# Attention kernel of a gated block: which step of the key loop multiplies by the values

## The chip, the cores and the metric

The kernel runs on the eight cores of one Trainium2 chip. Each core takes two of the sixteen batch entries and works alone; nothing is exchanged between cores. The metric is the device time in microseconds of the slowest core, and lower is better. Every time of the profile below is from one profiled execution, on its slowest core, core 6.

## The reference

The block has two parts, each added to its input through a gate:

```python
x = x + tanh(g_xattn[0]) * cross_attention(layernorm(x), ctx)        # x (16, 256, 128), ctx (16, 1601, 128)
x = x + tanh(g_ffn[0])   * experts(layernorm(x))

# cross_attention: 16 query heads, 4 key heads, head size 64, rotary positions on Q and K
scores = einsum("bhqd,bhkd->bhqk", Q, K) / 8 + rel_pos_bias[:, |q - k| clipped]
attn   = softmax(where(mask, scores, -1e9))
out    = einsum("bhqk,bhkd->bhqd", attn, V)  @ Wo

# experts: 8 experts of hidden size 512, the best 2 per token
h = gelu(einsum("td,ndh->tnh", x, w1) + b1);  y = einsum("tnh,nhd->tnd", h, w2) + b2
out = sum over the 2 best experts of weight * y
```

The change concerns the product `attn @ V` alone.

## The kernel before

A core has 2 batch entries with 4 key heads each, so 8 **units** (0 to 7), one per pair of batch entry and key head. A unit holds 4 query heads of 256 queries, 1024 query columns in all, and 1601 keys in 13 tiles of 128 keys (the last has 65). The loop over the units and the 13 **steps** of each (0 to 12) is lines 1001 to 1044 on TensorE; the other engines have loops over the same units and steps. The order of work on each engine is the order of the program text. Semaphores tie the engines together, and nothing is planned at run time.

What one key tile t of a unit goes through:

- **Scores** (`scores`, lines 834 and 839): TensorE writes keys by queries into one of two PSUM tiles, in four 512-column fp16 matmuls, two of a high part (L834) and two of a low part (L839). In step t it computes the scores of tile t + 1. It first waits until the exponentials of tile t - 1 are done, since that PSUM tile is the one it writes into.
- **Bias** (L1159): VectorE adds the position bias, for the first five key tiles only.
- **Exponentials** (L597): ScalarE reads the PSUM tile and writes `E`, a ring of four tiles (`ERING = 4`). Before it writes tile n, it waits for the product with the values of tile n - 4 (semaphore `pv_ps`) and for the sum of tile n - 4.
- **Sum** (L464, L469): GpSimd adds `E` into `esum`, which gives the softmax denominator. In unit 7 VectorE takes tiles 5, 7, 9, 11 and 12 of it (L1270, L1274), and both parts are read by the last denominator.
- **Values' product** (`times_v`, L859): TensorE multiplies `E` of a tile by V and adds into the PSUM bank `op`. It is four instructions over 512 columns in fp32, with weights of 64 columns: two go to the upper half of the output partitions and two to the lower. It waits for the exponentials of its tile.

The values' product of tile t - 1 is issued late in step t, after the scores of tile t + 1. Step 12 is the exception: it starts with the product of tile 11. The product of tile 12 comes in step 0 of the next unit, or after the first expert matmuls where the unit is the last.

Beside these, a step of a unit has work for the **following** unit and for the one **before**. `chunk` (L805) computes 32 score chunks whose row maxima VectorE takes (L1134, L1137), two or four in each of steps 0 to 9; steps 10 to 12 have none. `turn_maxima` (L816) in step 10 transposes the maxima, VectorE writes them as one row (L1151), and SyncE copies the row to the queries of the following unit (`max_row`, L333). `prep_round` (L755 to L757) projects and rotates keys and queries of a later pair of units, in some steps. `denominator` (L875) in step 4 and `out_proj` (L886) in step 11 (step 10 of unit 7) finish the unit before. Unit 7 has no following unit, and so no chunks.

After unit 7 the experts run (`up`, L755 to L757 again, and `down`, L949). Ahead of them come `up(0)`, the last values' product, `up(1)` and the denominator of unit 7 (L875), whose reciprocal VectorE takes (L1280).

Elements that the steps below touch: `times_v` (L850 to L861), `scores` (L818), `out_proj` (L879), `turn_maxima` (L813), the wait of the exponentials (L583 to L597), `normalise` (L494), `chunk_low` (L500) and the expert-weight steps `W_STEPS` (L94), which put two conversions on ScalarE (L655, L657) and a subtraction on GpSimd (L500) into steps 1, 4, 8 and 10 of unit 7.

Of the kernel before, what the change touches and what calls it, by code (L numbers as in the profile page):

```python
# [27 lines left out]
KT = (S2 + 127) // 128  # L28
# [42 lines left out]


FILLERS = {"round 5": 7, "round 6": 3, "queries": 4, "chunk": 1, "maxima": 3, "turned": 2, "values": 4}


AHEAD = 3
# [23 lines left out]
def rows(t):  # L100

    return min(128, S2 - t * 128)
# [7 lines left out]
def last_step(u, t):  # L110
    return divmod(u * KT + t - 1, KT)


def at_once(u, t):

    return u == 0 and t + 1 < NEAR
# [7 lines left out]
def flamingo_block(nc, x, ctxT, mask, g_x, g_f, wq, wk, wv, wo2, bias_f, bias_far, gateT, w1, b1T, w2, b2,  # L124
# [8 lines left out]
    with ctx:  # L133
# [610 lines left out]
        def _(pe):  # L744
            frees = {}

            def take(bk, *read_out):

                if bk in frees:
                    pe.wait_ge(*frees[bk])  # L750
                frees[bk] = read_out
# [39 lines left out]
            def chunk(v, i):  # L791

                g = v % HKV
                if v == 0 and i % (QT * NCH) == 0:
                    pe.wait_ge(s["direct_up"], 3 + i // (QT * NCH))
                if i == 0:
                    if v:
                        pe.wait_ge(s["k1_in"], copied(v // 2 + 1))
                        pe.wait_ge(s["q1_in"], copied(v // 2 + 1))
                    pe.wait_ge(s["row_in"], 32 * max(v // 2 + 1, 2))  # L800
                hq, c = divmod(i, NCH)
                k0, n, _ = CHUNKS[c]
                bk = maxima_bank(v, i)
                take(bk, s["pa_max"], PA * v + i + 1)
                pe.matmul(bank[bk][:, 0:n], Q1[0:MROW + 1, g, hq * 128:(hq + 1) * 128], K1[0:MROW + 1, g, k0:k0 + n],  # L805
                          start=True, stop=True).then_inc(s["pa_ps"], 1)

            def filler(place, bk):

                for _ in range(FILLERS[place]):  # L810
                    pe.matmul(bank[bk][:, 0:128], ones[:, :], ones[:, :], start=True, stop=True)

            def turn_maxima(v):  # L813
                take("mp", s["mT_sb"], v + 1)
                pe.wait_ge(s["pm_red"], v + 1)
                pe.transpose(mp[0:G * QT, 0:128], mred[:, :], ident[:, :]).then_inc(s["mt_ps"], 1)  # L816

            def scores(u, t, hf, high):  # L818

                n, r, g = KT * u + t, rows(t), u % HKV
                first = bool(high) == (t > 0)
                if hf == 0 and first:
                    if n < 2:
                        pe.wait_ge(s["pa_max"], PA)
                    else:
                        pe.wait_ge(s["e_up"], n - 1)
                cols, k = slice(hf * 512, hf * 512 + 512), slice(t * 128, t * 128 + r)
                o = stp[n % 2][0:r, cols]  # L830
                if high:
                    if t == 0 and hf == 0:
                        pe.wait_ge(s["max_in"], 16 * (u + 1))
                    last = pe.matmul(o, K1[0:XROW + 1, g, k], Q1[0:XROW + 1, g, cols], start=first, stop=not first)  # L834
                else:
                    if t == 0 and hf == 0:
                        pe.wait_ge(s["k2_in"], 64 * (u // 2 + 1))
                        pe.wait_ge(s["q2_in"], 64 * (u // 2 + 1))
                    last = pe.matmul(o, K2[:, g, k], Q2[:, g, cols], start=first, stop=not first)  # L839
                if not first and hf == 1:  # L840
                    last.then_inc(s["st_ps"], 1)
                elif not first and t == 0:
                    last.then_inc(s["st_half"], 1)

            def first_scores(u):
                for high in (0, 1):
                    for hf in range(2):
                        scores(u, 0, hf, high)

            def times_v(u, t):  # L850
                n, r, b, g = KT * u + t, rows(t), u // HKV, u % HKV
                pe.wait_ge(s["e_up"], n + 1)
                if t == 0:
                    take("op", s["o_sb"], u + 1)
                    pe.wait_ge(s["v_sb"], VROUNDS * (b + 1) if u else V_FIRST)
                if n == 2 * V_FIRST:
                    pe.wait_ge(s["v_sb"], VROUNDS)
                for hf in range(2):
                    last = pe.matmul(op[hf * D:hf * D + D, :], V[0:r, b, t, g * D:(g + 1) * D],  # L859
                                     E[0:r, n % ERING, hf * 512:hf * 512 + 512], start=(t == 0), stop=(t == KT - 1))  # L860
                last.then_inc(s["pv_ps"], 1)  # L861

            def denominator(u):

                take("mp", s["rden_up"], 2 * u + 1)
                parts = (u % 2,)
                if u < UNITS - 1:
                    pe.wait_ge(s["sum_up"], (KT - 1) * (u + 1))
                else:
                    pe.wait_ge(s["sum_up"], (KT - 1) * u + pool_sums(u, KT - 1))  # L870
                    pe.wait_ge(s["sum_dve"], len(DVE_SUMS) - 1)
                    parts = (u % 2, (u + 1) % 2)
                for i in parts:
                    for hf in range(2):
                        last = pe.matmul(mp[hf * D:hf * D + D, :], ones[:, 0:D], esum[:, i, hf * 512:hf * 512 + 512],  # L875
                                         start=(i == parts[0]), stop=(i == parts[-1]))
                last.then_inc(s["den_ps"], 1)

            def out_proj(u):  # L879
                take("mp", s["y_up"], u + 1)  # L880
                pe.wait_ge(s["on_up"], u + 1)
                if u == 0:
                    pe.wait_ge(s["const_in"], 16 * N_CONST)
                for q in range(QT):
                    for hh in range(2):
                        last = pe.matmul(mp[:, q * 128:(q + 1) * 128],  # L886
                                         onorm[:, hh * M + q * 128:hh * M + (q + 1) * 128],
                                         wo_sb[:, u % HKV * 2 + hh, :], start=(hh == 0), stop=(hh == 1))
                last.then_inc(s["wo_ps"], 1)
# [111 lines left out]
            for u in range(UNITS):  # L1001
                following = u + 1 < UNITS
                for t in range(KT):

                    chunks = list(range(PA_FROM[t], PA_FROM[t + 1])) if following else []
                    if t == KT - 1:
                        times_v(u, t - 1)
                    if t + 1 < KT:

                        for hf in range(2):  # L1010
                            if hf < len(chunks):
                                chunk(u + 1, chunks[hf])
                            scores(u, t + 1, hf, 1)
                            if t + 1 < NEAR:
                                scores(u, t + 1, hf, 0)
                        if t + 1 >= NEAR:
                            for hf in range(2):
                                scores(u, t + 1, hf, 0)
                    elif following:
                        first_scores(u + 1)  # L1020
                    if t == 4 and u:
                        denominator(u - 1)
                    if (u, t) in PREP and at_once(u, t):
                        prep_round(*PREP[u, t], "mp")
                    for i in chunks[2:]:
                        chunk(u + 1, i)
                    if t == OUT_STEP[u] and u:
                        out_proj(u - 1)
                    if KT * u + t and t < KT - 1:
                        times_v(*last_step(u, t))  # L1030
                    if t == 10 and following:
                        turn_maxima(u + 1)
                    if (u, t) in PREP and not at_once(u, t):
                        prep_round(*PREP[u, t], "mp")
                    if (u, t) == (0, 0):
                        pe.wait_ge(s["rope_mul"], ROUNDS + AHEAD)
                        filler("values", "op")
                        values(0, V_FIRST, "mp")
                    if (u, t) in V_STEPS:
                        values(1, V_STEPS[u, t], "mp")  # L1040
                    if u == FRONT_UNIT and t == 5:
                        turn_tokens(0)
                    if u == FRONT_UNIT and t == 7:
                        gate_logits(0)
# [438 lines left out]
```

## Time and profile before

| what | value |
|---|---|
| time, median of 3 runs | 404.56 us (404.27 to 404.64) |
| time of the profiled execution | 408.8 us |
| its span on the slowest core (core 6) | 407.0 us |
| spans of the other cores | 400.0 to 403.2 us |
| busy share of the span, core 6 | TensorE 93%, VectorE 69%, GpSimd 69%, ScalarE 48% |
| instructions with a record | 6055 |

A unit takes some 30 to 40 us, so units 0 to 7 fill about 290 of the 407 us. The start of the kernel (loads, projections, the first maxima) ends near 57 us, and the expert part begins near 346 us. In the profile PE is TensorE, PEld its weight loads, DVE VectorE, ACT ScalarE, POOL GpSimd and SP SyncE. A line number says which program line issued an instruction.

### The profile page before, as it was taken

The page shows a single profiled execution, that of the slowest core. Times are in us where ns is not written, and L with a number is a line of the kernel's source. Part 1 is how long each engine was busy: PE and PEld are TensorE (multiplying, and loading weights), DVE is VectorE, ACT ScalarE, POOL GpSimd, SP SyncE. Part 2 cuts the span into 40 slices and gives each one's busy share as a digit, 9 for nine tenths or more (in the row PEclk, how much of TensorE's full clock was granted, in tenths as well). Part 3 has the DMA queues.
Part 4 walks back from the last instruction along what each step waited for, and adds up shares of the span by engine and source line. Part 5 has one row for each costly group of instructions (what it writes and reads, how often), then busy time and mean ns, then how long its engine had stood idle before and what let it go on. Part 6 is the DMA issues. An engine that isn't in the chain of part 4 may idle for free.

```text
span 407.0 us, 6055 instructions; the slowest of 8 cores (400.0 to 407.0 us)
## 1 busy us (share of the span) xinstructions
PE 379.0 (93%) x2094; PEld 183.2 (45%) x2094; DVE 281.8 (69%) x700; ACT 195.3 (48%) x274; POOL 282.5 (69%) x142
## 2 busy tenths in 40 slices
PE   0678879999999999999999999999999999989997
PEld 0565653332334334443443333333233323679996
DVE  6886979777786969386959695774967526873422
ACT  4361324345533453464336444533574587867541
POOL 9264048987999898859697987999699899610000
PEclk9996999999999999999999999999999999999999
DMA  6988740525400360304003606403200101000000
GB/s 161 229 186 168 188 136 0 140 98 119 155 1 2 81 196 0 79 2 155 2 1 88 191 0 182 154 3 98 110 0 2 52 0 54 1 2 2 13 2 14
DMA packets 13526, 31.18 MB, mean 77 GB/s; under 512 B 2052, under 2 KB 3342, under 8 KB 13496
## 3 DMA queue, kind: packets, MB, share of 16 engines
q1 hardware_dynamic: 13496, 30.80, 27.7%
q8 instruction: 17, 0.28, 0.3%
q14 instruction: 13, 0.11, 0.1%
HBM read 22.72 MB, written 0.33 MB: 57 GB/s over the span
## 4 chain that ended last, share of the span: by engine, by line
PE 81%; DVE 7%; DMA 7%; SPq 2%; issue 1%; ACT 1%; DVEq 0%
PE op L859 25%; PE pa L805 11%; PE st L834 11%; PE st L839 10%; PE pa L949 6%; DMA WB<-bias_rel 3%; PE mp L755 3%; DMA bias_rel<-E 3%; PE mp L875 2%; PE mp L756 2%; PE mp L757 2%; DVE pm L1137 2%; PE st L755 2%; DVE st L1159 2%; PE mp L886 2%; PE st L757 2%
## 5 line engine op out<-in xcount | busy, mean ns | idle before, releaser
L469 POOL TENSOR_TENSOR esum<-esum,E 128x1024 f32<-128x1024 f32 (+1 forms) x83 | 197.4, 2378 | 18.9 <-ACT E L597 11.1
L597 ACT ACTIVATE E<-st 128x1024 f32<-128x1024 f32 (+1 forms) x104 | 106.1, 1022 | 147.9 <-PE st L839 74.3
L859 PE MATMUL op<-E,V 128*64 128x512 f32 (+1 forms) x416 | 110.9, 616 | 0.0
L1137 DVE TENSOR_REDUCE pm<-pa 128x1 f32<-128x481 f32 x112 | 68.4, 650 | 10.0 <-PE pa L805 8.6
L834 PE MATMUL st<-Q,K 66*128 66x512 f16 (+1 forms) x208 | 73.3, 381 | 2.0 <-DMA Q<-mT 1.4
L805 PE MATMUL pa<-K,Q 65*128 65x320 f16 x224 | 73.5, 337 | 0.9 <-issue 0.4
L839 PE MATMUL st<-Q,K 128*128 128x512 f16 (+1 forms) x208 | 67.3, 379 | 0.0
L1134 DVE CUSTOM_DVE_ANT_0 junk<-pa,WB 128x320 f32<-128x320 f32 x112 | 50.8, 488 | 21.2 <-PE pa L805 19.6
L1159 DVE SCALAR_TENSOR_TENSOR st<-WB,anyb,st 128x512 f32<-128x512 f32 (+1 forms) x48 | 48.0, 1017 | 17.6 <-PE st L834 15.2
L805 PEld LDWEIGHTS pa<-K,Q 65*128 65x128 f16 x224 | 21.2, 97 | 63.7 <-DVE pm L1134 34.4
L859 PEld LDWEIGHTS op<-E,V 128*64 128x64 f32 (+1 forms) x416 | 21.2, 135 | 33.7 <-issue 28.4
L666 ACT ACTIVATE arena<-st,b_sb 128x256 f32<-128x256 f32 x64 | 25.1, 477 | 15.7 <-PE st L757 15.7
L464 POOL TENSOR_TENSOR esum<-E 128x1024 f32<-128x1024 f32 x8 | 18.9, 2361 | 18.4 <-ACT E L597 18.4
L949 PE MATMUL pa<-arena 128*128 128x128 f32 x256 | 30.9, 275 | 0.0
L834 PEld LDWEIGHTS st<-Q,K 66*128 66x128 f16 (+1 forms) x208 | 19.6, 99 | 25.1 <-ACT E L597 9.7
L839 PEld LDWEIGHTS st<-Q,K 128*128 128x128 f16 (+1 forms) x208 | 20.0, 99 | 21.7 <-issue 4.9
L949 PEld LDWEIGHTS pa<-arena 128*128 128x128 f32 x256 | 29.7, 192 | 0.1
L1307 DVE SCALAR_TENSOR_TENSOR X<-pa,wsel,X 128x128 f32<-128x128 f32 x32 | 9.8, 346 | 26.2 <-PE pa L949 26.1
L452 POOL TENSOR_TENSOR arena<-arena 128x256 f32<-128x256 f32 (+1 forms) x14 | 9.8, 724 | 11.7 <-DVE arena L1102 11.7
L755 PE MATMUL st<-xnT,arena 128*128 128x256 f16 x64 | 17.5, 273 | 0.0
L756 PE MATMUL st<-xnT,arena 128*128 128x256 f16 x64 | 17.5, 273 | 0.0
L757 PE MATMUL st<-xnT,arena 128*128 128x256 f16 x64 | 17.5, 273 | 0.0
(169 smaller groups left out, 488.7 us busy)
## 6 DMA issues: line engine op xcount, KB each, us to landing
WB<-bias_rel SPq DMA_DIRECT2D x8, 1536.0 KB, 7.2
K<-arena SPq DMA_DIRECT2D x23, 200.1 KB, 3.8
Q<-arena SPq DMA_DIRECT2D x23, 128.0 KB, 2.3
stage<-in_w SPq DMA_DIRECT2D x4, 512.0 KB, 3.7
arena<-in_w SPq DMA_DIRECT2D x4, 512.0 KB, 5.5
arena<-in_ctxT SPq DMA_DIRECT2D x2, 512.0 KB, 4.7
arena<-in_rope_k SPq DMA_DIRECT2D x2, 512.0 KB, 10.3
stage<-in_wq SPq DMA_DIRECT2D x2, 512.0 KB, 9.8
```

The source lines that it names most:

```text
L469: pool.tensor_tensor(acc[0:r], acc[0:r], E[0:r, n % ERING, :], ALU.add).then_inc(s["sum_up"], 1)
L597: act.activation(E[0:r, n % ERING, :], stp[n % 2][0:r, :], ACT.Exp).then_inc(s["e_up"], 1)
L755: pe.matmul(o, ah, bh, start=True, stop=False)
L757: return pe.matmul(o, ah, bl, start=False, stop=True)
L805: pe.matmul(bank[bk][:, 0:n], Q1[0:MROW + 1, g, hq * 128:(hq + 1) * 128], K1[0:MROW + 1, g, k0:k0 + n], start=True, stop=True).then_inc(s[ ...
L834: last = pe.matmul(o, K1[0:XROW + 1, g, k], Q1[0:XROW + 1, g, cols], start=first, stop=not first)
L839: last = pe.matmul(o, K2[:, g, k], Q2[:, g, cols], start=first, stop=not first)
L859: last = pe.matmul(op[hf * D:hf * D + D, :], V[0:r, b, t, g * D:(g + 1) * D], E[0:r, n % ERING, hf * 512:hf * 512 + 512], start=(t == 0), ...
L949: last = pe.matmul(bank[bk][:, j * 128:(j + 1) * 128], hid[n % HBUF][:, t], W2[:, w], start=(c == 0), stop=(c == HC - 1))
L1134: dve.tensor_tensor_reduce(junk[:, i % 2, 0:n], src, WB[v % 2][:, j, a:a + n], 1.0, -3.0e38, ALU.add, ALU.max, pm[:, hq, c:c + 1]).then_in ...
L1137: dve.tensor_reduce(pm[:, hq, c:c + 1], src, AX.X, ALU.max).then_inc(s["pa_max"], 1)
L1159: dve.scalar_tensor_tensor(p3, WB[u % 2][:, j0:j0 + nj, t * 128:t * 128 + w], anyb[:, b:b + 1], p3, ALU.mult, ALU.add).then_inc(s["bias_do ...
```

## The change

A table names, per unit, the steps in which two key tiles' products stand together. In such a step t both tile t - 2 and tile t - 1 are multiplied, one straight after the other; in the step ahead of it none is; in every other step it is tile t - 1 as before. Only TensorE's loop is changed. No instruction is added or removed.

```diff
+TOGETHER = {0: (10, 12), 2: (12,), 4: (12,), 5: (10, 12), 6: (10, 12), 7: (6, 8, 10, 12)}
+
+def value_tiles(u, t):
+    later = TOGETHER.get(u, ())
+    return () if t + 1 in later else (t - 2, t - 1) if t in later else (t - 1,)
...
                     if t == KT - 1:
-                        times_v(u, t - 1)
+                        for i in value_tiles(u, t):
+                            times_v(u, i)
                     if t + 1 < KT:
...
                     if t == OUT_STEP[u] and u:
                         out_proj(u - 1)
-                    if KT * u + t and t < KT - 1:
-                        times_v(*last_step(u, t))
+                    if t == 0 and u:
+                        times_v(u - 1, KT - 1)
+                    elif 0 < t < KT - 1:
+                        for i in value_tiles(u, t):
+                            times_v(u, i)
                     if t == 10 and following:
                         turn_maxima(u + 1)
```

## Rows read from the trace of the kernel before

**Rows 1.** The page: busy shares by engine; shares of the chain that ended last.
```profile
PE 379.0 (93%) x2094; PEld 183.2 (45%) x2094; DVE 281.8 (69%) x700; ACT 195.3 (48%) x274; POOL 282.5 (69%) x142
...
PE 81%; DVE 7%; DMA 7%; SPq 2%; issue 1%; ACT 1%; DVEq 0%
```

**Rows 2.** Core 6; its busy time by engine (granted clock, DMA share, GB/s last).
```profile
core 6: 407.0 us, clock 0.992
...
33.00:41.00 8.00, 7.23 (x32) 5.39 (x33) 6.80 (x20) 0.71 (x2) 1.78 (x1) 0.57 1.02 190
```

**Rows 3.** PE's timeline, unit 5, steps 9 to 12 (start us, duration us, what).
```profile
276.20 1.08 PE L859 MATMUL op<-E,V 128*64 128x512 f32 x4
277.22 0.61 PE L834 MATMUL st<-Q,K 66*128 66x512 f16 x2
277.66 0.60 PE L839 MATMUL st<-Q,K 128*128 128x512 f16 x2
278.19 1.08 PE L859 MATMUL op<-E,V 128*64 128x512 f32 x4
279.20 0.27 PE L816 MATMUL mp<-ident,mred 128*8 128x128 f32 x1
...
281.16 1.94 PE L859 MATMUL op<-E,V 128*64 128x512 f32 x8
283.03 0.61 PE L839 MATMUL st<-Q,K 128*128 128x512 f16 x2
```

**Rows 4.** ACT's timeline, unit 5: exponentials of tile 9.
```profile
272.59 1.02 ACT L597 ACTIVATE E<-st 128x1024 f32<-128x1024 f32 x1 [1.79 <-PE st L839]
```

**Rows 5.** Waits in total: waiting engine and line, releaser, us, times, longest.
```profile
POOL esum L464 <- ACT E L597: 18.4, 8, 5.2
...
PE st L834 <- ACT E L597: 0.6, 2, 0.5
```

**Rows 6.** Timelines at the start of unit 1: SyncE's queue, then PE.
```profile
91.09 0.69 SPq L333 DMA_DIRECT2D Q<-mT  x1
...
94.75 0.30 PE L805 MATMUL pa<-K,Q 65*128 65x320 f16 x1 [0.35 <-issue]
```

**Rows 7.** PE's timeline, unit 7, from step 7 to the last denominator.
```profile
334.31 0.60 PE L834 MATMUL st<-Q,K 66*128 66x512 f16 x2
...
341.13 1.05 PE L886 MATMUL mp<-wo_sb,oraw 128*128 128x128 f32 x8
...
343.12 0.62 PE L834 MATMUL st<-Q,K 66*65 66x512 f16 x2
...
344.11 1.94 PE L859 MATMUL op<-E,V 128*64 128x512 f32 x8
...
349.81 1.94 PE L875 MATMUL mp<-esum,ones 128*64 128x512 f32 x8
```

**Rows 8.** ACT's timeline, unit 7: exponentials of tile 6, and of 10 and 11.
```profile
331.95 1.00 ACT L597 ACTIVATE E<-st 128x1024 f32<-128x1024 f32 x1
...
340.50 1.94 ACT L597 ACTIVATE E<-st 128x1024 f32<-128x1024 f32 x2 [0.93 <-POOL esum L469]
```

**Rows 9.** POOL's timeline, unit 7 and behind it.
```profile
338.02 5.66 POOL L469 TENSOR_TENSOR esum<-esum,E 128x1024 f32<-128x1024 f32 x2
...
345.75 3.33 POOL L469 TENSOR_TENSOR esum<-esum,E 128x1024 f32<-128x1024 f32 x1
...
355.40 1.29 POOL L494 TENSOR_TENSOR oraw<-oraw,rden 128x512 f32<-128x512 f32 x1 [2.16 <-DVE rden L1280]
```

**Rows 10.** PE's timeline: the output projection of unit 7.
```profile
356.83 1.13 PE L886 MATMUL mp<-wo_sb,oraw 128*128 128x128 f32 x8 [0.57 <-POOL oraw L494]
```

**Rows 11.** DVE's timeline: unit 7's sum of tile 9, then the last reciprocal.
```profile
338.43 3.04 DVE L1274 TENSOR_TENSOR esum<-esum,E 128x1024 f32<-128x1024 f32 x1 [2.61 <-ACT E L597]
...
351.97 3.36 DVE L1280 RECIPROCAL rden<-mp 128x512 f32<-128x512 f32 x1 [1.10 <-PE mp L875]
```

**Rows 12.** POOL's adds, by tile: duration ns min/median/max, first and last start.
```profile
L469 POOL TENSOR_TENSOR esum<-esum,E x83: 2346/2356/3332, 63.1 to 345.8; 128x1024 f32<-128x1024 f32 x76, 65x1024 f32<-65x1024 f32 x7
```

## The prediction, on record before the changed kernel ran

> **What bounds the kernel now.** I read the busy shares first and the chain that ended last second [rows 1]: the reader is to see that TensorE is busy for 93% of the span and makes up 81% of the chain, while GpSimd, busy for 69%, has no share in the chain at all. So a microsecond taken from TensorE's own sequence counts, as long as no other engine is just behind it. The waits come third [rows 5]: TensorE's matmuls wait for exponentials twice in the whole kernel, 0.6 us in all, so inside the units TensorE rarely waits. The timelines come last, around each place that the change touches.
>
> The time base first. The profiled execution took 408.8 us for a span of 407.0, so 1.8 us lie around the span. Its core 6 had a stretch at a lower clock: from 33 to 41 us the mean granted clock is 0.57, which is mostly the 1.2 GHz level, against 1.00 elsewhere [rows 2]. That lies before the first unit, and the change does nothing there. The next slowest core took 403.2 us, which with 1.8 gives 405.0, close to the median of 404.56. All gains below lie at full clock, and I subtract them from the median; from the profiled execution's own time the same sum would be taken off 408.8.
>
> **Which entries of the table do anything.** The six entries 12 (units 0, 2, 4, 5, 6, 7) change no order. Before, the product of tile 10 was the last thing that step 11 issued and the product of tile 11 the first thing of step 12, unless a `prep_round` stood between them, and that is so only in units 1 and 3, which the table leaves out. The trace shows it: the products of tiles 10 and 11 already stand as one run of eight instructions, at 281.16 in unit 5 [rows 3] and at 344.11 in unit 7 [rows 7]. Their waits are unchanged too. Cost and gain: 0.
>
> What is left are six places: step 10 of units 0, 5, 6 and 7, and steps 6 and 8 of unit 7. In each the product of tile t - 2 moves behind the scores of tile t + 1 (in unit 7's step 10 behind the output projection too) and meets the product of tile t - 1. Its four instructions are all that moves; no DMA and no queue is passed.
>
> **What one place gives.** A product that stands alone takes 1.01 us from its start to the start of the next instruction (278.19 to 279.20, [rows 3]). Two that stand together take 1.87 us (281.16 to 283.03), not 2.02, so 0.15 us of each is a handover that the pair pays once. There is one on entry too: two 512-column score matmuls follow one another in 0.44 us (277.22 to 277.66), but from the second pair of them to the product it is 0.53 us (277.66 to 278.19), 0.09 more. Pairing takes away one exit and one entry: 0.15 + 0.09 = 0.24 us. Six places give 1.44 us of TensorE time.
>
> The rule that bears on this is in the Trainium skill, "TensorEngine Tiling (Array Packing)", Key Properties: changing the tiling mode drains the engine, and these products use 64 columns where the scores use 128. The page "TensorE: Matmul & The Clock Gate", Single matmul latency, puts the part of a matmul that a stream hides at 166 ns at full clock; an estimate by that page with two such handovers saved per place is 0.33 us, and six places would give 2.0 us. The rows show 0.15 and 0.09, and the measurement decides.
>
> **Does anything wait at the new order?** The scores of tile t + 1 now come about 1.1 us earlier in step t, the 1.01 and 0.09 of the product that stood ahead of them, and they need the exponentials of tile t - 1.
> - Unit 5, step 10: scores of tile 11 move from 277.22 to about 276.1; the exponentials of tile 9 ended at 273.61 [rows 4]. 2.5 us of slack. I take units 0 and 6 as the same, since the same steps have the same work.
> - Unit 7, in its own frame. By 0.24 us per pair done, and 1.1 us for the product that now follows: scores of tile 7 come at about 331.2, of tile 8 at 334.31 - 0.24 = 334.07, tile 9 at 334.9, tile 10 at 337.8, tile 11 at 338.6. The tightest is tile 8, which needs the exponentials of tile 6, ended at 332.95 [rows 8]: 1.1 us of slack. The output projection comes at 341.13 - 1.6 = 339.5, and needs GpSimd's normalised values, ready when its next add starts at 338.02 [rows 9]: 1.5 us. The scores of tile 12 come at 343.12 - 0.72 = 342.4; they need the exponentials of tile 10, which GpSimd's sum of tile 6 holds to 340.50 and which end near 341.5 [rows 8]: 0.9 us.
> - The moved product itself is late by about 0.9 us. Who waits for it is the exponentials four tiles on: tile 8's product in unit 5 ends before 279.2, and tile 12's scores only begin there. Cost 0, and the cover is over two microseconds. If a cover failed, its excess would be paid.
> - `turn_maxima` still follows the product of tile 9, and so comes 0.24 us earlier.
>
> **Does the gain travel?** In units 0, 5 and 6 it is made in step 10 and must pass the start of the next unit. One place in the trace shows a wait there: chunk 0 of unit 1's loop at 94.75 stood 0.35 us [rows 6]. It needs query rows that SyncE sends behind the row of maxima (91.09), and that row comes from `turn_maxima`; so this wait moves with the gain. GpSimd could hold it back with the sums of the old unit, but it stands idle for the first exponentials of each unit (18.4 us over 8 units, [rows 5]), so it starts each unit anew. I take all of it: 3 x 0.24 = 0.72 us. The bounds are 0 and 0.72, and I stay at the upper, by the waits' row.
>
> **Unit 7 has a second bound.** The last denominator needs TensorE's position and also GpSimd's last add, which ends at 345.75 + 3.33 = 349.08; TensorE reaches it at 349.81 [rows 7, 9]. GpSimd's end does not depend on the gain of this unit: the add at 338.02 runs while the exponentials of tile 10 wait for it [rows 8], and the adds and subtractions behind it are back to back. From GpSimd's end to the matmul it released the nearest case took 0.14 us (355.40 + 1.29 = 356.69, then 356.83, [rows 9, 10]). So the denominator can start at 349.22 at the earliest: 0.59 us gained, not 0.72. Behind it VectorE's reciprocal waits for it (1.10 us idle, [rows 11]) and the rest hangs on that, so the 0.59 us arrive at the end. Bounds for this unit: 0.72 if GpSimd also ends earlier; 0 if it ends 0.6 us later.
>
> **Sum:** 0.72 + 0.59 = 1.31 us, about 0.3%. 404.56 - 1.31 = 403.25 us (from 408.8: 407.5).
>
> **Rivals.**
> 1. *The gain is lost at the units' starts.* Something fixed in time, such as the row of maxima in unit 7's start or the keys' copies, ends last there, and only unit 7's 0.59 us is left: 403.97 us, within 0.2%. For it: waits stand at those places. Against it: they hang on TensorE's own earlier work.
> 2. *The unit 7 gain is lost as well or instead*, because GpSimd ends later or ScalarE is late: 404.56 - 0.72 = 403.84 us, also within 0.2%; both losses together give 404.56 and no change.
> 3. *Slower: GpSimd's chain in unit 7 grows.* Its adds take 2.36 us alone, but 3.33 at 345.75, beside VectorE's last sum [rows 9, 12]. TensorE's gain lets VectorE's sum of tile 9 (338.43, 3.04 us long itself, [rows 11]) start about a microsecond earlier, onto GpSimd's normalisation, and the later ones can fall anew. Each meeting costs GpSimd 1.0 us. The kernel is slower only once GpSimd's last add ends after 349.67 + 0.72 = 350.39, 1.3 us later than now; two more meetings put the denominator at 351.2, 1.4 us later than now, and the kernel at 404.56 - 0.72 + 1.4 = 405.2 us. Against it: VectorE has four such sums either way, and all four already meet GpSimd's work. The Trainium skill, "GPSIMD Engine Reference", 1. Specifications, says that GpSimd shares its SBUF interfaces with VectorE and contends with its instructions of two SBUF inputs; the 3.33 us agrees.
> 4. *The entries 12 act after all*, and all twelve count: 404.56 - 12 x 0.24 = 401.7 us. The eight-instruction runs [rows 3, 7] speak against it.
>
> **Chances.** Forecast 0.78, rival 1 0.08, rival 2 0.08, rival 3 0.04, rival 4 0.02. What a measurement can tell from no change is 0.2%, 0.8 us. The forecast's own range is 402.9 to 403.7: up to 0.13 more gain if GpSimd doesn't hold, and the rest is the repeat runs' spread of 0.37 us. To leave out at most 2 in 10 I go from 402.8 to 404.1, which takes in rivals 1 and 2. Faster by over 0.2% means under 403.75: the forecast with a little of its upper end cut off, and rival 4, makes 0.79. Within 0.2%: 0.17. Slower: 0.04.
>
> **What would show it.** Right: TensorE's timeline has runs of eight value instructions, 1.87 us long, in step 10 of units 0, 5, 6 and 7 and steps 6 and 8 of unit 7, and the same as before in step 12; from a score to the next unit's first score units 0, 5 and 6 are 0.24 us shorter and the others unchanged; before the last denominator TensorE now waits a little for GpSimd, with GpSimd's last add ending where it did relative to unit 7's start. Wrong: a wait of TensorE on ScalarE ahead of scores in steps 6 to 11 of unit 7 or step 10 of the others; a pair longer than 1.87 us; GpSimd's last add ending more than 0.3 us later in unit 7's frame.

## The result and the profile after

The changed kernel took 403.25 us, the kernel before it 404.57 in the same batch (medians of 10 executions each). One of the ten executions of the changed kernel was slow (459.31 us, the four cores of one die at a mean granted clock of 0.82 to 0.83); such executions stand in the medians (this one would be 402.99 us without it) and are left out of the ratios. The ratio is 0.9958 with a 95% interval of 0.9937 to 0.9978, so a gain of 0.9 to 2.5 us. Taken a second time beside a later experiment it gave 403.38 against 404.80, ratio 0.9967 (0.9940 to 0.9993).

These intervals are as wide as the gain. The traces resolve far more: the time on TensorE's own timeline from one anchor instruction to the next agrees within 0.03 us on nearly all cores in units 2 to 7, and the medians of two traces of the changed kernel agree within 0.02 us (units 0 and 1, whose starts depend on loads, are looser on single cores). The anchors are the turned maxima (`turn_maxima`, step 10) and the denominator (step 4, and the last one). I use these intervals throughout; each is the median of eight cores.

| interval on TensorE | before | after | difference |
|---|---|---|---|
| unit 0: turned maxima to turned maxima (lowest core) | 37.93 | 37.67 | -0.26 |
| units 1 to 4, each denominator to turned maxima | 22.85, 21.87, 22.54, 21.22 | 22.84, 21.87, 22.54, 21.22 | 0 |
| unit 5, denominator to turned maxima | 18.94 | 18.70 | -0.24 |
| unit 6, denominator to turned maxima | 19.33 | 19.08 | -0.25 |
| units' starts, turned maxima to denominator, all | 14.95 ... 14.15 | the same | 0 |
| unit 7, denominator of unit 6 to that of unit 7 | 21.33 | 20.88 | -0.45 |

The sum is 1.20 us. The rest, from the last denominator to the end, is 57.2 us in both.

The profiled execution's span fell by more, from 407.0 to 401.2 us. That is mostly not the change: on core 6 the turned maxima of unit 0's step 10 start at 90.41 us before and at 85.59 after, so 4.82 of the 5.8 us lie ahead of them, and only 0.26 of these are the change's. The first row answers [rows 2]: core 6 had the full clock throughout this time. The next two answer [rows 1]: GpSimd, which had no share of the chain that ended last, now has 3%. First the cores' view of the changed kernel, then its page.

```profile
core 6: 401.2 us, clock 1.000
```

```profile
PE 376.0 (94%) x2094; PEld 182.7 (46%) x2094; DVE 280.1 (70%) x700; ACT 194.8 (49%) x274; POOL 282.8 (70%) x142
...
PE 76%; DVE 9%; DMA 5%; POOL 3%; issue 3%; SPq 2%; ACT 1%; DVEq 0%; ACTq 0%; POOLq 0%
```

TensorE's timeline of the changed kernel in unit 5, from the denominator to step 12 (start, duration, what), answers [rows 3]:

```profile
255.41 1.08 PE L884 MATMUL mp<-esum,ones 128*64 128x512 f32 x4
...
271.71 0.59 PE L848 MATMUL st<-Q,K 128*128 128x512 f16 x2
272.24 1.94 PE L868 MATMUL op<-E,V 128*64 128x512 f32 x8
274.11 0.27 PE L825 MATMUL mp<-ident,mred 128*8 128x128 f32 x1
...
275.08 1.05 PE L895 MATMUL mp<-wo_sb,oraw 128*128 128x128 f32 x8
276.07 1.94 PE L868 MATMUL op<-E,V 128*64 128x512 f32 x8
277.94 0.60 PE L848 MATMUL st<-Q,K 128*128 128x512 f16 x2
```

The reader is to see the new run of eight value instructions at 272.24, 1.87 us to the turned maxima, and the old one at 276.07, also 1.87. From 255.41 to 274.11 is 18.70 us, the interval of the table.

The same engine in unit 7, from the denominator of unit 6 to its own, answers [rows 7]:

```profile
323.13 1.08 PE L884 MATMUL mp<-esum,ones 128*64 128x512 f32 x4
...
326.84 1.94 PE L868 MATMUL op<-E,V 128*64 128x512 f32 x8
...
330.55 1.94 PE L868 MATMUL op<-E,V 128*64 128x512 f32 x8
...
335.14 1.94 PE L868 MATMUL op<-E,V 128*64 128x512 f32 x8
337.20 0.62 PE L843 MATMUL st<-Q,K 66*65 66x512 f16 x2
...
344.01 1.94 PE L884 MATMUL mp<-esum,ones 128*64 128x512 f32 x8
```

In the kernel before, the denominator of unit 6 started at 328.48, so the two unit 7s are laid over one another by taking 5.35 us from every time of before. Two things don't fit the prediction. The scores of tile 12 start at 337.20, though the pair ahead of them is through at 335.14 + 1.87 = 337.01: TensorE waits 0.19 us. And the last denominator starts at 344.01, 0.45 us earlier than before (349.81 - 5.35 = 344.46), where 0.59 was forecast.

Who caused it stands on the other three engines (ScalarE, then VectorE, then GpSimd, all of unit 7 of the changed kernel; they answer [rows 8, 11, 9]):

```profile
336.13 1.94 ACT L606 ACTIVATE E<-st 128x1024 f32<-128x1024 f32 x2 [3.22 <-POOL esum L478]
...
331.76 2.04 DVE L1287 TENSOR_TENSOR esum<-esum,E 128x1024 f32<-128x1024 f32 x1 [1.29 <-ACT E L606]
...
331.44 1.27 POOL L503 TENSOR_TENSOR oraw<-oraw,rden 128x512 f32<-128x512 f32 x1
332.68 5.84 POOL L478 TENSOR_TENSOR esum<-esum,E 128x1024 f32<-128x1024 f32 x2
...
340.58 3.33 POOL L478 TENSOR_TENSOR esum<-esum,E 128x1024 f32<-128x1024 f32 x1
```

The exponentials of tile 10 start at 336.13. Before they started at 340.50 [rows 8], which is 335.15 in this frame, so they are 0.98 us later. They wait for GpSimd's sum of tile 6. That sum starts at the same place as before (332.68 against 338.02 - 5.35 = 332.67), so it must take longer. The view of one line gives its three last adds, shortest, middle and longest in ns; kernel before, then after:

```profile
L469 POOL TENSOR_TENSOR esum<-esum,E x3: 2359/3162/3332, 338.0 to 345.8; 128x1024 f32<-128x1024 f32 x3
```

```profile
L478 POOL TENSOR_TENSOR esum<-esum,E x3: 2363/3331/3332, 332.7 to 340.6; 128x1024 f32<-128x1024 f32 x3
```

Before, the short add of 2.36 us was that of tile 6: the exponentials of tile 10 started 340.50 - 338.02 = 2.48 us behind its start. The 3.16 was tile 8's and the 3.33 the last. After, tile 6's takes 3.33 (the exponentials start 336.13 - 332.68 = 3.45 behind its start) and tile 8's 2.36. VectorE's sum of tile 9 [rows 11] started 0.41 us behind the start of GpSimd's add; now it starts 0.92 us ahead of it, at 331.76. So the meeting of the two engines was there before; it changed its victim, from the add that nobody waits for to the one that ScalarE waits for, and the two adds together became 0.17 us longer. That moves the last add's end from 349.08 - 5.35 = 343.73 to 343.91.

Which of the two is slow follows from which started first. Before, GpSimd's add of tile 6 started first. It took its 2.36 us, to 340.38, although VectorE's sum ran beside it for most of that time; the sum took 3.04 us and ended at 341.47, 1.09 us behind the add [rows 11]. After, VectorE's sum started while GpSimd's normalisation ran, and ended at 333.80, 1.09 us behind that (331.44 + 1.27 = 332.71). GpSimd's add of tile 6 started beside the running sum and ended at 336.01, 2.21 us behind it. The twelve traces of this case, all eight cores, hold no exception in unit 7: a sum of two operands on VectorE that started while GpSimd was at work ended 1.08 to 1.09 us behind GpSimd's instruction (288 cases); an add of GpSimd that started beside a running sum ended 2.21 to 2.23 us behind the sum and took 3.16 to 3.35 us (184 cases); one that started while no sum ran took 2.34 to 2.38 us, also where a sum came in behind it (96 cases). The one that starts second waits for the first.

### The profile page after: what moved, and what is told of

It reads as the page before. It is cut to its first block, busy times and chain, and to the rows that moved or that the text cites. A ratio compares the mean times of both kernels' runs of the same rounds, so it can differ in the third digit from the quotient of the medians.

```text
span 401.2 us, 6055 instructions; the slowest of 8 cores (398.1 to 401.2 us)
## 1 busy us (share of the span) xinstructions
PE 376.0 (94%) x2094; PEld 182.7 (46%) x2094; DVE 280.1 (70%) x700; ACT 194.8 (49%) x274; POOL 282.8 (70%) x142
## 4 chain that ended last, share of the span: by engine, by line
PE 76%; DVE 9%; DMA 5%; POOL 3%; issue 3%; SPq 2%; ACT 1%; DVEq 0%; ACTq 0%; POOLq 0%
PE op L868 23%; PE pa L814 11%; PE st L848 10%; PE st L843 9%; PE pa L958 6%; DMA bias_rel<-E 3%; PE mp L764 3%; DVE pm L1150 2%; DMA K<-mask_bias 2%; POOL esum L478 2%; PE mp L884 2%; DVE junk L1147 2%; PE mp L765 2%; PE mp L766 2%; PE st L764 2%
## 5 line engine op out<-in xcount | busy, mean ns | idle before, releaser
L868 PE MATMUL op<-E,V 128*64 128x512 f32 (+1 forms) x416 | 109.5, 614 | 0.0
```

## Experiments

e1_no7, e2_only7, e3_split, e5_chunks, e7_more10 and e8_sum9 have one execution each. Their time is a single value beside the median of before in the same batch, and what is said of them rests on the trace's intervals.

**e1_no7 and e2_only7: each half alone.** The table holds step 10 of units 0, 5 and 6 alone, or steps 6, 8 and 10 of unit 7 alone; no entry is 12.

```diff
-TOGETHER = {0: (10, 12), 2: (12,), 4: (12,), 5: (10, 12), 6: (10, 12), 7: (6, 8, 10, 12)}
+TOGETHER = {0: (10,), 5: (10,), 6: (10,)}          # e1_no7
+TOGETHER = {7: (6, 8, 10)}                         # e2_only7
```

> The pairs of unit 7 are undone; only step 10 of units 0, 5 and 6 is paired. Theory (a handover of 0.24 us is saved per pair and passes on to the next unit): on TensorE's timeline the stretch from the denominator of step 4 to the turned maxima of step 10 is 0.24 to 0.26 us shorter than before in units 5 and 6, unchanged in units 1 to 4, and unit 7 from its first denominator to its last takes 21.33 us as before. In all 0.75 us. Rival (the gain stands in step 10 but is given back at the unit's start): the stretch from the turned maxima to the next denominator grows by the same 0.25 us, and in all nothing is left.

> Only unit 7 is paired, in steps 6, 8 and 10. Theory (GpSimd's adds hold this unit): from the first to the last denominator 20.9 us against 21.33 before, 0.44 us less and not 0.73, with a wait of about 0.2 us ahead of the scores of tile 12 and one of about 0.1 us ahead of the last denominator. Rival (the missing 0.3 us comes from the state in which units 5 and 6 hand over, not from the pairs of unit 7): here the full 0.73 us is seen, 20.6 us.

Measured: e1_no7 took 402.99 us and e2_only7 402.84 (before: 403.69). In e1_no7 units 0, 5 and 6 are 0.26, 0.25 and 0.25 us shorter than before, every interval behind them is unchanged (15.80, 14.15) and unit 7 has 21.33. In e2_only7 units 0, 5 and 6 are as before, 37.93, 18.94 and 19.33, and unit 7 has 20.87, against 20.88 in the full change. What follows: the two halves add up, the gain of units 0, 5 and 6 passes the units' starts whole, the entries 12 do nothing, and unit 7's shortfall arises in unit 7's own pairs. The two device times, 0.7 and 0.85 us below before, are single executions and too coarse to tell the halves apart.

**e3_split: pairs that exist, taken apart.** The kernel before, with the output projection put between the products of tiles 10 and 11 in units 2, 4, 5 and 6.

```diff
+                    if t == 11 and u in (2, 4, 5, 6):
+                        times_v(u, t - 1)
                     if t == OUT_STEP[u] and u:
                         out_proj(u - 1)
```

> The kernel before, but in units 2, 4, 5 and 6 the output projection of step 11 stands between the products of tiles 10 and 11, which were adjacent there. Theory (a handover costs 0.15 us out and 0.09 us in, wherever it is): units 2, 4, 5 and 6 each take 0.24 us longer, 0.97 us in all, and units 1 and 3 nothing. Rival (the cost stands only between the products and fp16 scores, a change of number type, and the fp32 projection doesn't have it): nothing, or no more than 0.1 us per unit.

Measured: 404.81 us (before 403.69). The intervals of units 2, 4, 5 and 6 that hold step 11 grew by 0.26, 0.35, 0.35 and 0.35 us, and those of units 1 and 3 not at all. Taking a pair apart costs at least what putting one together gains, and the rival with no price falls; but three of four are 0.11 above the 0.24. TensorE's timeline of e3_split in unit 5, core 4, and below it the weight loads of the same stretch:

```profile
275.57 1.08 PE L859 MATMUL op<-E,V 128*64 128x512 f32 x4
276.58 1.16 PE L886 MATMUL mp<-wo_sb,oraw 128*128 128x128 f32 x8
277.67 1.08 PE L859 MATMUL op<-E,V 128*64 128x512 f32 x4
278.68 0.60 PE L839 MATMUL st<-Q,K 128*128 128x512 f16 x2
```

```profile
274.50 0.08 PEld L816 LDWEIGHTS mp<-ident,mred 128*8 128x8 f32 x1 [0.81 <-issue]
...
275.57 0.20 PEld L859 LDWEIGHTS op<-E,V 128*64 128x64 f32 x4 [0.41 <-issue]
276.58 0.97 PEld L886 LDWEIGHTS mp<-wo_sb,oraw 128*128 128x128 f32 x8 [0.81 <-issue]
277.67 0.20 PEld L859 LDWEIGHTS op<-E,V 128*64 128x64 f32 x4
278.68 0.11 PEld L839 LDWEIGHTS st<-Q,K 128*128 128x128 f16 x2 [0.81 <-issue]
```

Behind a product with the values the weight load unit stands idle for 0.81 us and loads the next weights only when the next instruction itself starts (276.58 in both views). Ahead of a product it is the same (0.41 us idle, then 275.57 in both views). So at a handover no weight load runs ahead of its matmul. The output projection takes 277.67 - 276.58 = 1.09 us there, against 0.99 in the changed kernel, where scores stand ahead of it (275.08 to 276.07) and its first weights are loaded during them. A first load of fp32 weights that isn't hidden costs the projection 0.10 us more, and that is the 0.11.

Unit 2 agrees, by another way. There the projection took 1.08 us in the kernel before too (core 4, 162.07 to 163.15), although scores stood ahead of it: its bank was still being emptied by ScalarE (L579), the weight load unit was idle for 0.30 us for that, and loaded at 162.06. So that part was not new there, and unit 2 pays 0.26 us only.

**e4_den: other 64-column instructions next to each other.** The denominator of units 0 to 5, issued in step 4 of the unit behind, goes behind the last two chunks, and so right ahead of the values' product. It also has 64-column weights, but another operand and another PSUM bank.

```diff
-                    if t == 4 and u:
-                        denominator(u - 1)
                     if (u, t) in PREP and at_once(u, t):
                         prep_round(*PREP[u, t], "mp")
                     for i in chunks[2:]:
                         chunk(u + 1, i)
+                    if t == 4 and u:
+                        denominator(u - 1)
```

> The changed kernel, and in step 4 of units 1 to 6 the denominator stands behind the last two score chunks instead of ahead of them, so that its four 64-column instructions meet the four of the values' product. Theory (what is paid is the handover of any run of 64-column products, not of the values' ones alone): 0.24 us less per unit, 1.46 us in all against the changed kernel, 401.8 us. Rival 1 (the chunks now meet VectorE earlier and TensorE waits for a maxima bank): 0 to 0.1 us per unit, 403 us. Rival 2 (the later denominator delays ScalarE's reciprocal and the exponentials): slower than the changed kernel.

Measured: 401.86 us (before 403.69), ratio to before 0.9956 (0.9942 to 0.9971). Against the changed kernel the stretches from turned maxima to turned maxima that hold step 4 of units 1 to 6 fell by 0.09, 0.11, 0.11, 0.11, 0.13 and 0.11 us, 0.66 in all: some half of the 0.24 each, so the theory had the mechanism and not the size, and its first rival's wait exists as well. The timeline of e4_den, unit 5, step 4, core 4:

```profile
252.35 0.72 PE L814 MATMUL pa<-K,Q 65*128 65x481 f16 x2
253.00 1.08 PE L884 MATMUL mp<-esum,ones 128*64 128x512 f32 x4
253.91 1.03 PE L868 MATMUL op<-E,V 128*64 128x512 f32 x4
254.87 0.31 PE L814 MATMUL pa<-K,Q 65*128 65x320 f16 x1
```

Denominator and product together take 254.87 - 253.00 = 1.87 us, exactly a pair's time. So the handover is between 64 and 128 columns; operand, bank and purpose don't matter. But the two chunks now take 0.65 us instead of 0.51 (255.22 to 255.73 in the changed kernel), because the denominator no longer stands ahead of them and the second one waits for VectorE's bank. That takes 0.14 of the 0.24 again.

**e5_chunks: pairs where chunks stand.** The changed kernel, with pairs also in steps 6 and 8 of units 5 and 6.

```diff
-... 5: (10, 12), 6: (10, 12), ...
+... 5: (6, 8, 10, 12), 6: (6, 8, 10, 12), ...
```

> The changed kernel with pairs in steps 6 and 8 of units 5 and 6 as well, that is in steps whose light neighbour has four score chunks. Theory (a product between the chunks is the time in which VectorE empties the two maxima banks, so the light step makes TensorE wait for it): the 0.24 us of each pair is spent again, and the stretch from the denominator to the turned maxima of units 5 and 6 (18.70 and 19.08 us in the changed kernel) stays within 0.1 us or grows by up to 0.6. Rival (banks and VectorE have room, any pair gives its 0.24 us): 0.48 us less in each unit.

Measured: 403.64 us (before 404.67). Against the changed kernel unit 5 is 0.78 us longer and unit 6 0.20, so the rival, in which the pairs gain there as elsewhere, falls; the 0.78 is also more than the 0.6 that the theory allowed. TensorE, then VectorE, unit 5 on core 4:

```profile
258.38 0.72 PE L814 MATMUL pa<-K,Q 65*128 65x481 f16 x2
259.50 0.31 PE L814 MATMUL pa<-K,Q 65*128 65x320 f16 x1 [0.40 <-DVE pm L1150]
...
261.46 1.94 PE L868 MATMUL op<-E,V 128*64 128x512 f32 x8
```

```profile
258.78 1.22 DVE L1150 TENSOR_REDUCE pm<-pa 128x1 f32<-128x481 f32 x2
...
263.86 0.49 DVE L1147 CUSTOM_DVE_ANT_0 junk<-pa,WB 128x320 f32<-128x320 f32 x1 [1.36 <-PE pa L814]
```

In a step with four chunks the product with the values is the time in which VectorE empties the chunks' banks. Without it TensorE waits 0.40 us for a bank, and while the pair runs VectorE has nothing to do for 1.36 us. It happens in both of unit 5's steps without a product. In unit 6 no such wait is listed: work for the experts (`turn_tokens` in step 5, 0.44 us, and `gate_logits` in step 7, 0.51 us) stands between the chunks there, and covers a part of what the product covered.

**e7_more10: step 10 of the other units.** The changed kernel with pairs in step 10 of units 1 to 4 too.

```diff
-TOGETHER = {0: (10, 12), 2: (12,), 4: (12,), ...
+TOGETHER = {0: (10, 12), 1: (10,), 2: (10, 12), 3: (10,), 4: (10, 12), ...
```

> The changed kernel with a pair in step 10 of units 1 to 4 as well. Theory (the gain stands where step 9 has no later user of the shared bank behind the product; where it has one, that one now comes 1.1 us earlier and waits for VectorE): unit 4 is 0.24 us shorter from denominator to turned maxima; units 1 and 3, whose step 9 ends with a projection round, are 0.3 to 0.7 us longer; unit 2, whose step 9 ends with a value projection, lies between. Rival: all four are 0.24 us shorter.

Measured: 405.32 us (before 404.67). Unit 4 gained 0.25 us, units 1, 2 and 3 lost 0.69, 0.68 and 0.68. Unit 2 had been expected to lie between; it lost as much as its neighbours. TensorE and VectorE, unit 1, step 9, core 4:

```profile
119.58 0.72 PE L814 MATMUL pa<-K,Q 65*128 65x481 f16 x2
121.05 0.28 PE L764 MATMUL mp<-arena 128*128 128x256 f16 x1 [0.76 <-DVE arena L1129]
```

```profile
119.78 0.42 DVE L1120 TENSOR_TENSOR arena<-mp,arena 128x256 f32<-128x256 f32 x1
...
120.57 0.42 DVE L1129 TENSOR_TENSOR arena<-mp,arena 128x256 f32<-128x256 f32 x1
```

Units 1 and 3 have a `prep_round` in step 9, and unit 2 a projection of V (`values`), which writes the same bank and waits there for the same 0.76 us (core 4, 159.37). The product that stood between the chunks and it covered VectorE's rotation of the round before; with the product gone, TensorE stands at its bank for 0.76 us. The price of that step, 0.68 + 0.25, is nearly four times the gain.

**e8_sum9: the meeting in unit 7 taken away.** The changed kernel, with VectorE's sum of tile 9 issued in step 10, behind the residual.

```diff
                         residual(u - 1)
+                        if u == UNITS - 1:
+                            last_sums(9)
...
-                        if t in DVE_SUMS[1:]:
+                        if t in DVE_SUMS[1:] and t != 9:
                             last_sums(t)
```

> The changed kernel, but VectorE adds tile 9 of unit 7 in step 10, behind the residual, instead of in step 9, so it no longer meets GpSimd's sum of tile 6. Theory (GpSimd's whole chain, not the single add, decides): the exponentials of tile 10 come about 1 us earlier and the 0.2 us wait ahead of the scores of tile 12 is gone, but GpSimd's last add ends where it did, so the wait ahead of the last denominator grows to 0.3 us and unit 7 takes 20.88 us as before. Rival (the late sum of tile 6 itself costs the 0.2 us): 20.7 us.

Measured: 402.96 us (before 404.67); unit 7 has 21.03 us, which neither number gave (20.88 and 20.7). Core 4: TensorE, VectorE, GpSimd.

```profile
333.84 1.94 PE L868 MATMUL op<-E,V 128*64 128x512 f32 x8
335.71 0.62 PE L843 MATMUL st<-Q,K 66*65 66x512 f16 x2
...
342.87 1.94 PE L884 MATMUL mp<-esum,ones 128*64 128x512 f32 x8 [0.40 <-DVE esum L1287]
```

```profile
334.35 8.38 DVE L1287 TENSOR_TENSOR esum<-esum,E 128x1024 f32<-128x1024 f32 x3
```

```profile
331.38 4.87 POOL L478 TENSOR_TENSOR esum<-esum,E 128x1024 f32<-128x1024 f32 x2
...
338.31 3.33 POOL L478 TENSOR_TENSOR esum<-esum,E 128x1024 f32<-128x1024 f32 x1
```

The first half of the reading of unit 7 is shown by it: without VectorE's sum beside them the adds of tiles 6 and 8 take 4.87 us instead of 5.84, and the wait ahead of the scores of tile 12 is gone (333.84 + 1.87 = 335.71). But VectorE's three sums then stand back to back for 8.38 us, and the last denominator waits 0.40 us for them. The bound moved from one engine to the other.

**e6_pool: GpSimd's other work in unit 7 moved.** The changed kernel, with GpSimd's subtraction of expert weights of step 4 put into step 8 and those of steps 8 and 10 into step 10; ScalarE's and SyncE's parts stay.

```diff
+LOW_STEPS = {(6, 3): (0,), (6, 8): (1,), (7, 1): (2,), (7, 8): (3,), (7, 10): (4, 5)}
...
-                    if (u, t) in W_STEPS:
-                        chunk_low(W_STEPS[u, t])
+                    for i in LOW_STEPS.get((u, t), ()):
+                        chunk_low(i)
```

> The changed kernel, but in unit 7 GpSimd's expert-weight subtractions stand behind its sums: the one of step 4 in step 8, those of steps 8 and 10 both behind the sum of tile 10. Theory (GpSimd's chain holds unit 7 and nothing else does): from the first to the last denominator 20.6 us, the full 0.73 us less than before and 0.29 less than the changed kernel. Rival (TensorE's own work or the exponentials hold it): 20.88 us.

Measured: 403.04 us, ratio to before 0.9947 (0.9926 to 0.9968). Unit 7 has 20.57 us, 0.76 less than before: three whole pairs, and the rival's 20.88 falls. ScalarE, GpSimd and TensorE of e6_pool in unit 7, core 4:

```profile
331.49 1.94 ACT L607 ACTIVATE E<-st 128x1024 f32<-128x1024 f32 x2 [1.11 <-POOL esum L479]
```

```profile
336.76 3.32 POOL L479 TENSOR_TENSOR esum<-esum,E 128x1024 f32<-128x1024 f32 x1
```

```profile
334.49 0.62 PE L844 MATMUL st<-Q,K 66*65 66x512 f16 x2
...
341.18 1.94 PE L885 MATMUL mp<-esum,ones 128*64 128x512 f32 x8
```

The exponentials of tile 10 are done near 332.5, two microseconds ahead of the scores of tile 12, and GpSimd's last add ends at 340.08, 1.10 us ahead of the denominator. Both parts of the shortfall, 0.19 and 0.12 us, are gone at once, so both were GpSimd's lateness. (The edit also moves GpSimd's instructions against VectorE's sums; its last add takes 3.32 us here as well.)

**e9_best, beside after_again.** Step 10 of unit 4, e4_den's order and e6_pool's steps in one kernel, and the changed kernel again on the same chip.

```diff
+TOGETHER = {..., 4: (10, 12), ...}   and the edits of e4_den and e6_pool
```

> The changed kernel with three edits together, each of which gained alone: step 10 of unit 4 also has a pair (0.26 us), the denominators of units 1 to 6 stand ahead of the values' product, behind the last chunks of step 4 (0.67 us over six units), and GpSimd's subtractions of the expert weights stand in other steps (0.31 us in unit 7). Theory (each gain is TensorE's own time, at places that don't touch each other, and travels to the end): from the first turned maxima to the last denominator 258.48 - 1.24 = 257.2 us, the kernel some 1.2 us below the changed one and 2.4 to 2.5 below the one before. Rival 1 (a common resource holds the end: the three gains come up against GpSimd's or VectorE's sums in unit 7, as the changed kernel's own did there): units 1 to 6 give their 0.93 us, unit 7 stays near 20.88 us, 257.55 in all. Rival 2 (the gain of the denominators is lost where pairs and denominators stand in the same unit, since the next unit starts earlier against the row of maxima): units 4 to 6 give nothing more than pairs alone, 257.8 in all.

> The changed kernel once more, unedited, beside the version above on the same chip. Theory: the same intervals on TensorE as in its first trace (258.42 to 258.55 us from the first turned maxima to the last denominator) and some 1.3 us below the kernel before; it sets the resolution for the comparison of the two. Rival (the intervals of a trace vary from execution to execution by more than the 0.1 us that I argue with): it is off by over 0.15 us in some unit.

Measured, from the turned maxima of unit 0's step 10 to the last denominator: e9_best 257.19 to 257.55 us on the eight cores, median 257.29, after_again 258.44 to 258.54, median 258.51. The difference of 1.22 agrees with the 1.24 of the sum, with unit 7 at 20.57, unit 4's pair at its 0.26 and the denominators at their 0.11 or so in units with pairs as in those without. Both rivals of e9_best fall, and so does that of after_again: no interval of the changed kernel's two traces differs by 0.15 us. By device time e9_best took 402.76 us, ratio 0.9946 (0.9922 to 0.9970) to before; after_again 403.38 and 0.9967. That is 0.6 us, or 0.8 by the ratios, where the traces say 1.2; the intervals overlap, and the device times alone don't tell the two kernels apart. Against the kernel before, the traces give e9_best 2.4 us (1.20 + 1.22).

## Why the prediction was right, and where it was wrong

- *TensorE's own sequence bounds the units.* Held: in units 0, 5 and 6 each TensorE saving arrived whole (0.26, 0.24, 0.25).
- *The entries 12 do nothing.* Held: e1_no7 and e2_only7 have none and match the full change in every interval; rival 4 is out. The gain of 0.45 us in unit 7 alone rules out rival 2's loss of all of it.
- *0.15 + 0.09 us for one place.* Held, at 0.24 to 0.26. The mechanism is better known now. At a handover no weight load runs ahead (e3_split), and with fp32 weights of 128 columns behind it the exit is 0.26 instead of 0.15. The starts of the single instructions show where the 0.15 lies: in unit 5's old run they come, two by two, at 281.16, 281.64, 282.07 and 282.50, and the next scores at 283.03. So 0.05 of it stands behind the first two instructions of a run, on the entry's side, and 0.10 stands at the exit. That is about the length of the load that isn't hidden: the fp16 weights of the scores load in 0.10 us, and the projection's fp32 weights, with 0.10 + 0.10 at the exit, in 0.19. Ahead of the turned maxima the exit is 0.10 as well (278.19 to 279.20, [rows 3]) though their 8 columns load in 0.08. The Trainium skill, "TensorE: Matmul & The Clock Gate", Step-by-step: what each phase is for, says that TensorE pulls weight loads ahead of running matmuls, when the row groups don't conflict or the load goes to the background weight buffer. Between instructions of equal tiling the rows agree (a pair has no gap); between 64 and 128 columns, either way, the idle time ahead of each load (0.81 and 0.41 us) shows that here it doesn't happen. The rule that the prediction took from the Trainium skill, "TensorEngine Tiling (Array Packing)", Key Properties, that changing the tiling mode drains the engine, agrees with both, and e4_den shows that an instruction with another operand but equal tiling pays nothing. Two times the 166 ns of the Trainium skill, "TensorE: Matmul & The Clock Gate", Single matmul latency, which is the prediction's estimate of 0.33 us, is more than any place gave.
- *No wait at the new order in units 0, 5, 6.* Held there, but the reason is narrower than I wrote. The prediction looked at who waits for ScalarE, and not at the step that loses its product. The gain is free only where no further chunks follow that step (step 9 has four, but step 10 none) and no projection into the shared bank stands at its end: e5_chunks and e7_more10 lose 0.2 to 0.8 us per unit with the same edit elsewhere.
- *The gain travels through the units' starts.* Held: starts of the units unchanged, e1_no7 alone shows it. In unit 1's start the wait of 0.35 us [rows 6] is now 0.36, and moved along. Rival 1 is out.
- *Unit 7: 0.59 us.* This step failed in size: it gave 0.45. Two of its sentences were wrong. "0.9 us of slack" ahead of the scores of tile 12 took the start of tile 10's exponentials as fixed at 340.50; they came 0.98 us later in the frame, and 0.9 of slack became a wait of 0.19. And "GpSimd's end does not depend on the gain of this unit" was off by 0.18 us: its last add ended that much later, which left TensorE another 0.12 us behind (the denominator starts 0.10 us after that end, where the prediction took 0.14). So 0.76 - 0.19 - 0.12 = 0.45. My bound from GpSimd's end alone was met by an end that moved. Rival 3's mechanism, VectorE's sum coming earlier and meeting GpSimd elsewhere, is what acted, but as a shift of one meeting and not as two more: 0.14 us instead of a loss. Nor does each meeting cost GpSimd 1.0 us, as that rival had it: it pays only where its add starts second, and else VectorE pays.
- *The sum.* Forecast 1.31, traces 1.20: two small errors with opposite signs, the places a little above 0.24 (+0.03 over three) and unit 7 below (-0.14). That the median of 403.25 equals the forecast is luck: the interval of the measured gain is 1.6 us wide, and one execution less moves the median by 0.26.

What stays open: why the entry costs what it does, and whether the exit is the load itself or a drain that ends as the load begins; no kernel changed one apart from the other. How much of the 4.82 us ahead of unit 0's turned maxima is the stretch at 1.2 GHz and how much the scatter of the loads was not tried either.

## What to carry to other kernels

Where matmuls of different column tiling alternate on a full TensorE, put those of equal tiling next to each other, of whatever operand or bank, but only where the instruction that is moved away isn't the cover under which another engine empties the bank that comes next: read who waits in the step that gets empty, not only in the step that gets full. A slack computed from another engine's times is good only if those times stay: when an engine's order is moved by a microsecond, look at which of two contending instructions will now start second, and who waits for exactly that one. And where a late engine has work with no near deadline, moving that work behind the awaited one is worth more than moving the awaited work.

## What the runs showed of the hardware

- The size of a handover between 64-column and 128-column weights at full clock: 0.09 us in, 0.15 us out with fp16 weights next, 0.26 out with fp32 weights of 128 columns next, 0.24 to 0.26 for a place, nothing between two 64-column instructions of different operands (1.87 us together, both as E, V twice and as ones, esum with E, V).
- GpSimd's add of two SBUF operands takes 2.34 to 2.38 us when it starts first and 3.16 to 3.35 when it starts beside a running two-operand sum of VectorE. The sum of VectorE takes 1.50 us where GpSimd is nearly done as it starts, and 3.04 where GpSimd's add started 0.41 us ahead of it. Each time the one that started second ended a fixed time behind the first: 1.08 to 1.09 us for VectorE, 2.21 to 2.23 for GpSimd. The Trainium skill, "GPSIMD Engine Reference", 1. Specifications, names a contention of the two engines with two SBUF inputs on VectorE, and the trace agrees. A shift of 1.3 us in the start of one sum changed which of two adds took the extra 0.97 us.
